# The last inner piece of both channel halves at the end of the MLP's second product, and a short piece over 128 rows

**Profile.** One profiled execution on the slowest core, in us unless ns is written; L12 is line 12 of the kernel. 1 busy time (PEld: TensorE's weight loads), 2 busy tenths in 40 slices (PEclk: granted clock), 3 DMA queues, 4 the chain that ended last, 5 costly groups with the idle time before them and its releaser, 6 DMA issues. The chain is left out here.

```text
span 4226.2 us, 81841 instructions
## 1 busy us (share of the span) xinstructions
PE 3855.5 (91%) x26448; PEld 2741.4 (65%) x26448; DVE 2800.9 (66%) x6360; ACT 2475.8 (59%) x4925; POOL 1349.8 (32%) x1202
## 2 busy tenths in 40 slices
PE   5999989899989769999999999969998998999797
PEld 4888867688867643444444444348887676888675
DVE  3788845688854537777777677248886457888554
ACT  2777744577764222666666666737776445777542
POOL 1555511355531112111111111025554104555210
PEclk8999989999989986999999999999999999999898
DMA  4000010000000100000000000020000100000002
GB/s 140 1 0 0 0 49 0 15 1 0 0 7 0 43 0 3 3 3 3 3 3 3 4 3 4 1 95 1 0 0 7 41 0 15 0 0 0 8 0 80
DMA packets 43297, 57.00 MB, mean 13 GB/s; under 512 B 19824, under 2 KB 35008, under 8 KB 42304
## 3 DMA queue, kind: packets, MB, share of 16 engines
q1 hardware_dynamic: 43072, 54.16, 3.8%
HBM read 39.98 MB, written 12.59 MB: 12 GB/s over the span
## 5 line engine op out<-in xcount | busy, mean ns | idle before, releaser
L1675 DVE TENSOR_REDUCE arena<-banks 128x1 f32<-128x512 f32 (+3 forms) x1280 | 718.5, 605 | 308.7 <-PE banks L1058 156.4
L1243 ACT ACTIVATE local_space<-local_space 128x256 f32<-128x256 f32 x1024 | 601.3, 589 | 363.3 <-DVE local_space L1523 363.3
L1370 ACT ACTIVATE arena<-banks 128x1024 f32<-128x1024 f32 (+3 forms) x640 | 553.9, 894 | 278.3 <-PE banks L1106 145.8
L1058 PE MATMUL banks<-arena 96*128 96x512 bf16 (+3 forms) x1280 | 426.5, 368 | 38.9 <-ACT arena L1356 18.6
L1765 POOL TENSOR_TENSOR local_space<-local_space 128x1024 f32<-128x1024 f32 x128 | 301.8, 2358 | 355.5 <-DVE local_space L1470 355.5
L801 PE MATMUL banks<-wq_hi,ht_hi 128*128 128x512 f32 x768 | 318.9, 415 | 59.7 <-POOL ht_lo L1758 59.7
L1106 PE MATMUL banks<-arena 108*128 108x512 bf16 (+3 forms) x1280 | 352.0, 349 | 1.6 <-ACT arena L1370 1.2
L1058 PEld LDWEIGHTS banks<-arena 96*128 96x128 bf16 x1280 | 116.5, 98 | 364.3 <-DVE arena L1675 193.9
L1588 DVE SCALAR_TENSOR_TENSOR local_space<-banks,layer_space,local_space 128x512 f32<-128x512 f32 (+1 forms) x192 | 143.8, 749 | 292.3 <-ACT local_space L1291 182.9
L1771 POOL TENSOR_TENSOR local_space<-local_space,half_neg 128x8 f32<-128x8 f32 x128 | 210.9, 1648 | 394.7 <-DVE local_space L1533 380.5
L1518 DVE CUSTOM_DVE_ANT_0 local_space<-banks,const 128x256 f32<-128x256 f32 x800 | 291.9, 421 | 45.6 <-PE banks L862 43.9
(11 more groups left out here) (164 smaller groups left out, 8207.0 us busy)
## 6 DMA issues: line engine op xcount, KB each, us to landing
resid<-XB SPq DMA_DIRECT2D x2, 4098.0 KB, 12.4
layer_space<-in_tables SPq DMA_DIRECT2D x4, 2048.0 KB, 15.7
layer_space<-in_L_ffn_wqkv SPq DMA_DIRECT2D x4, 1536.0 KB, 10.9
XB<-resid SPq DMA_DIRECT2D x12, 512.0 KB, 7.6
layer_space<-in_L_ffn_w SPq DMA_DIRECT2D x8, 640.0 KB
arena<-in_L_attn_x SPq DMA_DIRECT2D x8, 512.0 KB, 5.0
out<-arena SPq DMA_DIRECT2D x8, 512.0 KB, 3.0
XB<-resid SPq DMA_DIRECT2D x4, 513.0 KB, 5.8
```

The costliest lines, as they stand in the source:

```text
L1058: last = mm(bank[:, 0:w], QT[own][0:KS, h, (4 * qb + r) * P:(4 * qb + r + 1) * P], KTc[own][0:KS, h, kc * BLK:kc * BLK + w], start=True, s ...
L1243: nc.scalar.activation(S[:, h, :], S[:, h, :], ACT.Exp, bias=NMX[:, h:h + 1], scale=RN[:, rn, h:h + 1], accum_out=SUM[:, h:h + 1]).then_in ...
L1370: nc.scalar.activation(PR[:, t % 2, 2 * hp:2 * hp + 2, 0:w], banks[:, 2 * hp:2 * hp + 2, 0:w], ACT.Exp, scale=CSCALE).then_inc(e_done, 1)
L1675: nc.vector.reduce_max(MXP[qb % 2][:, r * HG + h, kc:kc + 1], banks[:, bank_of(kind, it), 0:w], AX.X).then_inc(s1_max, 1)
```

**Old kernel.**

| what | value |
|---|---|
| profiled execution | 4227.98 us |
| its span, first to last instruction | 4226.2 us |
| median of 3 runs | 4227.96 us (4226.47 to 4231.45) |
| PE busy | 3855.5 us, 91% of the span |
| PE weight loads busy | 2741.4 us, 65% |
| VectorE busy | 2800.9 us, 66% |
| ScalarE busy | 2475.8 us, 59% |
| GpSimd busy | 1349.8 us, 32% |

**Computes.**

```python
HID = int(DIM * 4 * 2 / 3)            # 682
h = shift_token(x)
h = (h - mu) / jnp.sqrt(var + 1e-05) * lg + lb
h = h @ w1 + b1                       # 256 -> 2 * 682
a, g = jnp.split(h, 2, axis=-1)
h = a * jax.nn.gelu(g, approximate=False)
x = x + h @ w2 + b2                   # 682 -> 256: the second product
```

**Patch.** In `down`, the order of the pairs (half, piece) becomes: pieces 0 to 4 of half 0, pieces 0 to 4 of half 1, then piece 5 of half 0 and piece 5 of half 1. The waits go with their pairs: `y_added` ahead of piece 0 of a half, `ag_low` ahead of each piece of half 0. `w2_ready` is raised after piece 5 of each half. The second product of the short piece takes all 128 rows of `w2_lo` and `AG_hi` instead of 64, which adds the product of the two low parts to the sum.

```diff
-                    for ch in range(KD):
+
+                    for ch, c in [(ch, c) for ch in range(KD) for c in range(NC - 1)] + [(ch, NC - 1) for ch in range(KD)]:
                         cols = slice(ch * P, (ch + 1) * P)
-                        if not first:
+                        if c == 0 and not first:
                             pe.wait_ge(y_added, W(2, n - 1, ch + 1))
-                        for c in range(NC):
-                            if ch == 0:
-                                pe.wait_ge(ag_low, W(NC, n, c + 1))
-                            if c == RESTC:
-                                mm(banks[:, 6 + ch, :], w2_hi[:, c, cols], AG_hi[:, c, :], start=False, stop=False)
-                                mm(banks[:, 6 + ch, :], w2_lo[0:64, c, cols], AG_hi[0:64, c, :], start=False, stop=False)
-                                continue
-                            high, low = AG_hi[:, c, :], AG_lo[:, FULL.index(c), :]
-                            for i, (w, h) in enumerate(((w2_hi, high), (w2_hi, low), (w2_lo, high))):
-                                last = mm(banks[:, 6 + ch, :], w[:, c, cols], h,
-                                          start=(c == 0 and i == 0), stop=(c == NC - 1 and i == 2))
-                        last.then_inc(w2_ready, 1)
+                        if ch == 0:
+                            pe.wait_ge(ag_low, W(NC, n, c + 1))
+                        if c == RESTC:
+
+                            mm(banks[:, 6 + ch, :], w2_hi[:, c, cols], AG_hi[:, c, :], start=False, stop=False)
+                            mm(banks[:, 6 + ch, :], w2_lo[:, c, cols], AG_hi[:, c, :], start=False, stop=False)
+                            continue
+                        high, low = AG_hi[:, c, :], AG_lo[:, FULL.index(c), :]
+                        for i, (w, h) in enumerate(((w2_hi, high), (w2_hi, low), (w2_lo, high))):
+                            last = mm(banks[:, 6 + ch, :], w[:, c, cols], h,
+                                      start=(c == 0 and i == 0), stop=(c == NC - 1 and i == 2))
+                        if c == NC - 1:
+                            last.then_inc(w2_ready, 1)
```

**Forecast.** TensorE was taken to set the pace in the MLP, its second product losing time at the short piece and at `ag_lo` waits. Savings 14.0 + 3.1 - 0.3 = 16.8 us gave 4227.98 - 16.8 = 4211 us, range 4206 to 4217.

**Effect.** New time over old: 0.9961, so close to no change.

| | before | after |
|---|---|---|
| median of 7 runs | 4229.23 us | 4210.16 us |
| lowest and highest run | 4226.47, 4231.45 | 4203.37, 4216.42 |
| profiled execution | 4227.98 us | 4210.16 us |
| its span (against the earlier trace rows) | 4226.2 us | 4208.4 us |

The ratio is 0.9961 with a 95% interval of 0.995 to 0.9971, so 16.5 us less, and 12 to 21 by the interval. In the code of the changed kernel the two products of the short piece stand on lines 953 and 954, those of the full pieces on 958, the low parts on 1596 and the output additions on 1607.

The account below looks back on a forecast made before the run.

Parts of the forecast that it names:

- 0.40 us in the second half of each step: Short piece over 128 rows: nothing is waited for in the second half, so all is saved, 32 x 0.40 us.
- Nothing in the first half of a steady step: Short piece over 128 rows: first-half gain costed at nothing, hidden by VectorE's `ag_lo` holding piece 3 until 661.36 us.
- my list of signs: What the profile after should show; among signs of being wrong, waits for `ag_lo` growing by what PE gains.
- 0.09 us for the order: Moving piece 5 to the end removes the late start behind its wait: 0.09 us in each of 28 steady steps.
- The open bank: Rival: returning to the first half's unfinished bank breaks the pace, 25.6 us lost, net 8.8 us slower, 4237 us; chance 0.03.
- the rows are not the cause: Rival: the short piece, not its 64 rows, breaks the pace; only 2.5 us saved, 4225 us; chance 0.05.
- The additions: VectorE's two output additions, back to back at the step's end, finish 0.17 us ahead of `dev`, costing nothing inside the loop.
- T: The start of the last product of an MLP step, from which the forecast timed the additions and `dev`.
- The 0.3 us at the ends of the phases: Cost of the additions where nothing covers them, at the end of each MLP phase: 4 x 0.07 us.
- 0.78 us in the last step of a phase: Without the VectorE cover both halves gain, 0.39 us each, in 4 last steps: 3.1 us together.
- about 3 us on all such shifts together: Allowance in the range for changed low-clock lengths after pauses between phases, at some ten places, in either direction.

Follow-up runs that it names:

- rows_only: The kernel before, old order kept, with only the short piece's second product taken over 128 rows; 4212.8 us, ratio 0.9965.
- late_three_64: The kernel with pieces 3 to 5 of both halves last, its short piece's second product put back on 64 rows; 4195.58 us, ratio 0.9923.
- order_only: The changed kernel with the short piece's second product back on 64 rows, so only the new order remains; 4222.7 us, ratio 0.9992.
- late_three: The changed kernel reordered: pieces 0 to 2 of each half, then pieces 3, 4 and 5, each of half 0 then half 1; 4173.61 us, ratio 0.988.
- two_short: The changed kernel with both short-piece products on 64 rows, the low part of that piece's activations left out; 4223.42 us, ratio 0.9993.
- add_late: The changed kernel with two more VectorE reductions ahead of the output additions of every step; 4213.45 us, ratio 0.9964.

**Why the prediction came out, point by point.**

The forecast of 4211 us met 4210.16, by a sum of 16.8 us whose large terms were each found in the trace. That the two are less than 1 us apart is luck, since the seven runs of the changed kernel spread over 13 us; what bears the forecast out is the account of the steps below.

- *0.40 us in the second half of each step*: 0.38 us by `rows_only`, 0.40 per half by `late_three_64`. Held.
- *Nothing in the first half of a steady step, since VectorE holds piece 3*: held. The gain is there and PE stands it out before piece 3. With these waits gone the same edit is worth 0.80 us a step instead of 0.40. Here my list of signs was badly put: I wrote that the forecast would be wrong if the waits for `ag_lo` grew by what PE gains. They grew by 6.7 us, 28 times 0.24: what PE gains ahead of piece 3, in the half that I had costed at nothing, it now stands out there.
- *0.09 us for the order, and not the wait that is listed for piece 5*: held, 0.09 us by `order_only`.
- *The open bank is not dear*: held. `late_three` changes bank seven times in a step at the even pace.
- *The argument against "the rows are not the cause"* failed. I set the 498 ns of the 64-row product against the 390 of a full one. In `two_short` a 64-row product behind another takes 392 ns: by itself it isn't dearer. The rule of the Trainium skill ("TensorE: Matmul & The Clock Gate", "Why this matters for your kernels"), that a single product of few rows takes the time of a full one, agrees with that row. What filling up the rows saves is the change between 128 and 64 rows (128\*128 and 64\*128 in the rows of the profile). The Trainium skill, "TensorEngine Tiling (Array Packing)", section "Tiling Modes", says under its key properties that switching the tiling mode drains TensorE. The trace agrees in so far as the change is what costs: about 0.4 us there and back, for one 64-row product between (0.40) or for two (a step 0.43 us longer).
- *The additions* were mis-sized. I had the first one start at T - 0.11 us and 0.17 us to spare ahead of `dev`. It starts at T + 0.10 (662.27 against 662.17), and by the rows 0.06 us are left. They are nearer 0.14: in `add_late`, where the additions hold `dev`, it starts 0.08 us ahead of their end (667.74 against 667.82). The step that missed is that I gave the first addition the distance of the second, 0.57 us. The trace of before had it otherwise: the first half's last product starts at 664.17 us, and the first addition 0.78 us behind it, at 664.95. It still costs nothing, and `add_late` shows that another 0.7 us would have been covered by the 1.04 us ahead of the variance product. The 0.3 us at the ends of the phases did not come: there the pair ends at T + 1.18 us (last section), where the single addition of before ended at T + 1.17 (772.58 + 0.75, with the last product at 772.16).
- *0.78 us in the last step of a phase*: held. Four starts that took 1.30 us take 0.90 in the changed kernel, so 0.40 us in each of two halves.

The row of the kernel before for the additions, and those of the changed kernel for the last step of a phase:

```profile
664.17 0.39 PE L957 MATMUL banks<-ag_hi,w_lo 128*128 128x512 f32 x1
```

```profile
757.53 0.39 PE L953 MATMUL banks<-ag_hi,w_hi 128*128 128x512 f32 x1
...
758.43 0.39 PE L958 MATMUL banks<-ag_hi,w_lo 128*128 128x512 f32 x1
```

The sum of what the steps show is 28 x 0.48 + 4 x 0.80 = 16.6 us. The medians give 19.1, the spans of the two profiled executions 17.8. The timelines let the MLP be read apart from the rest: the four MLP phases, each from the start of its first mean to the start of the last product in its last step, and what is left of the span (us).

| kernel | four MLP phases | against before | rest of the span |
|---|---|---|---|
| before | 919.72 | | 3306.5 |
| `order_only` | 917.91 | -1.81 | 3303.2 |
| `rows_only` | 905.84 | -13.88 | 3303.5 |
| changed | 902.43 | -17.29 | 3305.9 |
| `two_short` | 919.00 | -0.72 | 3310.8 |
| `late_three` | 865.97 | -53.75 | 3298.8 |
| `late_three_64` | 891.72 | -28.00 | 3302.8 |
| `add_late` | 902.85 | -16.87 | 3312.0 |

So the change takes 17.3 us out of the MLP itself, against 16.8 forecast. `late_three_64` lies 25.75 us above `late_three` there, the 25.6 of its theory, where the medians gave 22. The rest of the span differs by 13 us over the eight profiles, about as much as whole runs of one kernel do.

**What to carry to other kernels.**

A product over a part of the array's rows between products over all of them costs the change there and back, here 0.40 us; where the other rows can hold something harmless, a full product is cheaper. Before an edit of a stream is priced, look at what is waited for next in it: the same 0.40 us were worth everything in the half that waits for nothing and nothing in the half that does. And an order is best made by putting all work that is ready ahead of the first wait: the change moved only the last piece, whose wait cost least, and moving the two pieces ahead of it as well gave 1.33 us a step more.

**What the runs showed that I had not expected.**

*An addition in the loop starts later than the same one written out.* In the last step of a phase, which isn't in the loop, the first addition starts 0.43 us behind the first half's last product (762.97 us), at T - 0.25:

```profile
762.97 0.39 PE L958 MATMUL banks<-ag_hi,w_lo 128*128 128x512 f32 x1
...
763.40 1.43 DVE L1607 SCALAR_TENSOR_TENSOR XA<-banks,layer_space,XB 128x512 f32<-128x512 f32 x2 [4.73 <-PE banks L958]
...
763.65 0.39 PE L958 MATMUL banks<-ag_hi,w_lo 128*128 128x512 f32 x1
```

In the loop it starts 0.77 us behind it (661.50 to 662.27), while the reductions of `add_late`, whose addresses don't depend on the step, start 0.43 us behind it there too (664.79 to 665.22). The sequencer of VectorE has register instructions on the line of the addition (duration in ns):

```profile
L1607 DVEq FUSED_REGOPS  x48: 82/156/222, 609.4 to 4147.0; - x48
```

That the difference of 0.34 us is the computing of the address behind the wait fits this, but no run separated it.

*Whole runs of one kernel lie further apart than its steps.* The seven runs of the changed kernel spread over 13 us, with a mean granted clock of 0.962 in the fastest and 0.959 in the slowest; the steady steps of all four MLP phases agree within 0.05 us in each profile (26.74 to 26.77 us before, 26.25 to 26.27 in the changed kernel). So I looked for the spread outside the MLP. One place where the two profiled executions differ is the attention ahead of the fourth MLP: from the last product of the third MLP to the first mean of the fourth it is 456.4 us in the kernel before and 460.4 in the changed one. At its end PE still has work and the clock falls. Here is a stretch of the changed kernel (us, PE busy, granted clock, DMA):

```profile
3930.00:3940.00 10.00, 8.06 (x53) 0.57 0.00 0
```

And here are the two of the kernel before that it answers to, which runs some 16 us behind by then:

```profile
3940.00:3950.00 10.00, 7.19 (x52) 0.86 0.00 1
3950.00:3960.00 10.00, 4.59 (x38) 0.84 0.24 74
```

I had put about 3 us on all such shifts together, from places where the clock rises after a pause; here it differs ahead of one, at 0.57 against 0.86 and 0.84, and this place alone differs by 4.0 us. In the profiles of the six other kernels the same stretch takes from 456.2 to 460.7 us; in `add_late`, which has the order of the changed kernel, 457.5. What decides it, and how much of the spread it makes, wasn't tested.
